# Sorted-expert stage of a two-block transformer kernel: rows scattered without their bias copy, the bias added by a one-hot matmul per tile

## Chip, cores and metric

One core of one Trainium2 chip runs the whole program in one launch. The metric is the device time of that launch in microseconds (us). All data is 32-bit float unless a row says otherwise.

## What is computed

The input x has 4 sequences of 512 rows of 256 numbers. Two blocks follow each other, each an attention and a feed-forward part, each part with a residual and a layer norm. The change lies in the last part, a mixture of 8 experts where each row goes to its best expert only:

```python
logits = jnp.einsum('bsh,he->bse', x, Wg)
probs = jax.nn.softmax(logits, axis=-1)
onehot = jax.nn.one_hot(jnp.argmax(probs, axis=-1), E)
combine = onehot * probs
y = jnp.einsum('bsh,ehd->bsed', x, W) + b
out = jnp.einsum('bsed,bse->bsd', y, combine)
...
x = _layernorm(x + out)
```

So a row x with expert e and probability p becomes layernorm(x + p * (x @ W[e] + b[e])).

## The kernel before, in words

The rows of x lie in SBUF as 16 tiles of 128 rows (NT = 16, D = 256, E = 8). The program is a sequence of blocks; in a block each engine has its own list of instructions in the order written, and all order between engines is by semaphores. Between blocks all engines meet. Only the last two blocks are touched.

`phase_out_proj` (lines 905 to 1043) is the output projection of the second attention. Per tile it transposes, multiplies by W, adds the residual, normalises (`ln`) and writes the result into `g.XR[:, c, 0:D]`; then it makes the gate logits. Beside this, SP fills the scratch tensor `sorted_scratch` in HBM with zeros (line 927, from a tile of zeros that POOL fills at line 1043) and loads the routing constants (line 928), the expert biases (929) and the expert weights (931). The scratch has NTS = 23 tiles of 128 rows: 16 tiles of real rows, and 7 more because each expert's rows begin on a tile of their own.

`phase_moe` (lines 2056 to 2259) has two halves. The front half finds for each row its expert and its slot in the sorted order: a chain of small DVE operations (lines 2206 to 2235) with three matmuls of PE between (2101 to 2106). Its result is `slot`. The row that is scattered has XW = 514 numbers: x (256), x plus p*b[e] (256), p, and the row's number. To make the second part, DVE multiplies the one-hot choice by p (2223, `moe_combine`), PE transposes that (2111), ACT copies it out (2155), PE multiplies each tile's 8 x 128 piece by the bias matrix (2118), and DVE adds the product to x (2238, semaphore `xb_ok`). POOL scatters each tile by an indirect DMA (2187) once `xb_ok` has counted it. PE then runs NFILL = 10 matmuls whose results nobody reads (2121).

The back half is the loop over the 23 sorted tiles. SP and ACT load them (2093, 2159) when all 16 scatters have landed (`sorted_st`). In tile t PE transposes the rows (2131), ACT copies them to SBUF (2165), PE reads the tile's expert number (2135) and multiplies by that expert's weights (2140, an f32 matmul of 128 x 256 is two passes, so four for the two halves of D), DVE computes p * product + (x + p*b[e]) (2250), then the layer norm: statistics (871, 875) on DVE, root (881) on ACT, 885 and 891 on DVE, the application (897) on ACT, which is issued four tiles late. POOL scatters the finished tile to the output (2192). PE's order is transpose(0), then for each t transpose(t+1), product(t). ACT's order is copy(t), root(t-2), application(t-4).

Of the kernel before, what the change touches and what calls it, by code (L numbers as in the profile page):

```python
# [13 lines left out]
ALU = mybir.AluOpType  # L14
# [2038 lines left out]
ROUTE = list(itertools.accumulate((0, NT, E * E, NTS, NT, P)))  # L2053


def phase_moe(nc, g):
# [3 lines left out]
    with ExitStack() as ctx:  # L2060
# [4 lines left out]
        lim, below, tile_no, row_no, before = (rt[:, ROUTE[i]:ROUTE[i + 1]] for i in range(5))  # L2065
# [31 lines left out]
        @block.tensor  # L2097
        def _(pe):
            pe.wait_ge(gt, 6)
            pe.wait_ge(g.route_ld, 16)  # L2100
# [33 lines left out]
            def product(t):
                e = pe.value_load(expert[0:1, t:t + 1], min_val=0, max_val=E - 1)
                if t >= 2:
                    pe.wait_ge(u_ok, t - 1)
                pe.wait_ge(t_sb, t + 1)
                for k in range(KD):
                    last = nc.tensor.matmul(ps[:, 4 + t % 2, 0:D], xT[:, t % 2, k, :], We[:, k, bass.ds(e, 1), :].rearrange("p e n -> p (e n)"), start=(k == 0), stop=(k == KD - 1))  # L2140
                last.then_inc(y_ps, 1)

            sortedT(0)
            for t in range(NTS):
                if t + 1 < NTS:
                    sortedT(t + 1)
                product(t)

        @block.scalar
        def _(act):  # L2150
            act.wait_ge(gt, 3)
            nc.scalar.activation(pr[:, :, :], lg[:, :, :], ACT.Exp).then_inc(ex_ok, 1)
            for q in range(NG):
                act.wait_ge(ct_ps, q + 1)
                nc.scalar.copy(cT[:, q * G4:(q + 1) * G4, :], ps[0:E, 2 + q, :].rearrange("p (c m) -> p c m", c=G4)).then_inc(ct_sb, 1)
# [4 lines left out]
            for t in range(NTS + 4):  # L2160
# [7 lines left out]
                if 4 <= t:  # L2168
# [3 lines left out]
                    ln.apply_act(act, s, yo[:, s % 4, :], xs[:, s, D:2 * D])  # L2172

        @block.gpsimd
        def _(pool):
# [4 lines left out]
            nc.gpsimd.tensor_copy(XR[:, :, 2 * D + 1], row_no).then_inc(id_ok, 1)  # L2180
# [4 lines left out]
            for c in range(NT):  # L2185
                pool.wait_ge(xb_ok, c + 1)
# [9 lines left out]
        def _(dve):  # L2196
# [25 lines left out]
            step(nc.vector.reciprocal(XR[:, :, 2 * D], sm[:, :]))  # L2222
            step(nc.vector.tensor_tensor(cb[:, :, :], oh[:, :, :], bcast(XR[:, 0, 2 * D:2 * D + 1], [[XW, NT], [0, E]]), ALU.mult))
# [19 lines left out]
            nc.vector.tensor_copy(expert[:, :], ef[:, :]).then_inc(expert_ok, 1)  # L2243

            for t in range(NTS + 3):
                if t < NTS:
                    dve.wait_ge(x_ld[load_of[t]], 16)
                    nc.vector.tensor_scalar(row[:, t:t + 1], xs[:, t, 2 * D + 1:2 * D + 2], -1.0, float(2 * B * N), ALU.mult, ALU.add).then_inc(row_ok, 1)
                    dve.wait_ge(y_ps, t + 1)
                    nc.vector.scalar_tensor_tensor(out=xs[:, t, D:2 * D], in0=ps[:, 4 + t % 2, 0:D], scalar=xs[:, t, 2 * D:2 * D + 1], in1=xs[:, t, D:2 * D], op0=ALU.mult, op1=ALU.add).then_inc(u_ok, 1)  # L2250
                if 3 <= t:
                    ln.rstd(dve, t - 3)
                if t < NTS:
                    dve.wait_ge(u_ok, t + 1)
                    ln.stats(dve, t, xs[:, t, D:2 * D])
# [84 lines left out]
def consts():  # L2340
# [15 lines left out]
                                 2 * B * N - (N * (q // R) + R * np.arange(NT)[None, :] + q % R), q < k], 1).astype(np.float32),  # L2356
# [37 lines left out]
```

## Time and profile before

| | us |
|---|---|
| median of three runs (lowest, highest) | 1075.17 (1071.95, 1082.6) |
| the execution that was profiled | 1075.17 |
| its span in the trace | 1073.4 |
| first instruction of `phase_moe` | 985.67 |
| first expert tile on PE | 1021.81 |
| last output scatter begins | 1067.96 |

The profile comes from one execution. Times in it count from the start of the span; the execution's time is 1.77 us longer than the span. A busy share is an average over stages with different limits, so what the change touches is read from the last 130 us alone: the chain of waits says what ended last there, and the timeline says when each engine did what.

### The profile page before, as it was taken

The page shows a single profiled execution, that of the slowest core. Times are in us where ns is not written, and L with a number is a line of the kernel's source. Part 1 is how long each engine was busy: PE and PEld are TensorE (multiplying, and loading weights), DVE is VectorE, ACT ScalarE, POOL GpSimd, SP SyncE. Part 2 cuts the span into 40 slices and gives each one's busy share as a digit, 9 for nine tenths or more (in the row PEclk, how much of TensorE's full clock was granted, in tenths as well). Part 3 has the DMA queues.
Part 4 walks back from the last instruction along what each step waited for, and adds up shares of the span by engine and source line. Part 5 has one row for each costly group of instructions (what it writes and reads, how often), then busy time and mean ns, then how long its engine had stood idle before and what let it go on. Part 6 is the DMA issues. An engine that isn't in the chain of part 4 may idle for free. (4 is left out here: it accounts for less than half of the span.)

```text
span 1073.4 us, 21548 instructions
## 1 busy us (share of the span) xinstructions
PE 917.8 (86%) x7991; PEld 599.4 (56%) x7991; DVE 610.8 (57%) x2052; ACT 462.5 (43%) x1050; POOL 287.4 (27%) x538
## 2 busy tenths in 40 slices
PE   6865906899969999998999899969899999988874
PEld 3544906777735555546986355534365555467453
DVE  1873794555547777736333635450377777366354
ACT  2563602000005656663232876463256666645054
POOL 1770311455512333330001200000023333340535
PEclk9995556655558999999688999869789999998788
DMA  5055443412200432002000000000000000083461
GB/s 120 4 115 123 133 157 114 95 40 80 62 18 1 95 125 60 2 1 89 1 1 22 6 0 1 1 1 1 1 1 1 2 2 2 1 213 99 160 255 48
DMA packets 54432, 60.42 MB, mean 56 GB/s; under 512 B 9049, under 2 KB 40247, under 8 KB 54072
## 3 DMA queue, kind: packets, MB, share of 16 engines
q1 hardware_dynamic: 43976, 44.31, 15.5%
q10 hardware_dynamic: 7488, 6.85, 2.4%
q0 software_dynamic: 2864, 7.89, 2.1%
q8 instruction: 64, 1.05, 0.4%
q14 instruction: 40, 0.33, 0.1%
HBM read 29.75 MB, written 25.99 MB: 52 GB/s over the span
## 5 line engine op out<-in xcount | busy, mean ns | idle before, releaser
L816 DVE CUSTOM_DVE_ANT_0 l_masked_scores<-psum,mask_q_rows 128x384 bf16<-128x384 f32 (+3 forms) x512 | 225.0, 488 | 77.0 <-PE psum L763 76.2
L838 ACT ACTIVATE l_probs<-psum 128x512 f32<-128x512 f32 (+1 forms) x384 | 186.3, 527 | 150.7 <-PE psum L749 150.0
L851 POOL TENSOR_SCALAR_AFFINE_SELECT l_probs<-l_probs 128x256 f32<-128x256 f32 x256 | 101.0, 406 | 380.9 <-ACT l_probs L838 380.7
L763 PE MATMUL psum<-kb_heads,q_heads 32*128 32x384 f32 (+3 forms) x512 | 109.4, 510 | 10.7 <-DVE l_neg_max_rows L805 8.7
L763 PE MATMUL psum<-l_k_heads,l_q_heads 32*128 32x384 f32 (+3 forms) x512 | 109.4, 509 | 4.6 <-DVE l_neg_max_rows L805 2.7
L749 PE MATMUL psum<-l_q_and_max,l_k_heads 32*128 32x256 f32 (+3 forms) x512 | 112.4, 472 | 0.0
L749 PE MATMUL psum<-l_q_and_max,kb_heads 32*128 32x256 f32 (+3 forms) x512 | 112.3, 472 | 0.0
L781 PE MATMUL psum<-l_probs,rows_32k 128*32 128x512 f32 (+3 forms) x1024 | 97.6, 459 | 2.9 <-POOL l_probs L851 2.9
L749 PEld LDWEIGHTS psum<-l_q_and_max,l_k_heads 32*128 32x128 f32 x512 | 59.0, 188 | 52.0 <-ACT l_probs L838 42.4
L749 PEld LDWEIGHTS psum<-l_q_and_max,kb_heads 32*128 32x128 f32 x512 | 58.9, 188 | 52.0 <-ACT l_probs L838 42.3
L641 POOL TENSOR_TENSOR v_new_and_ones<-v_and_k_rows 32x128 f32<-32x128 f32 x128 | 54.8, 445 | 49.7 <-DVE v_and_k_rows L618 46.0
L763 PEld LDWEIGHTS psum<-kb_heads,q_heads 32*128 32x128 f32 x512 | 53.4, 199 | 21.0 <-DVE l_neg_max_rows L805 8.9
L590 PE MATMUL psum<-eye_and_state,kT 32*128 32x64 f32 x1024 | 62.6, 416 | 2.5 <-PEq L46 1.5
L763 PEld LDWEIGHTS psum<-l_k_heads,l_q_heads 32*128 32x128 f32 x512 | 53.3, 198 | 15.6 <-DVE l_neg_max_rows L816 6.3
L618 DVE TENSOR_TENSOR v_and_k_rows<-psum,own_columns 128x512 f32<-128x512 f32 x64 | 44.2, 691 | 30.4 <-PE psum L590 30.4
L590 PEld LDWEIGHTS psum<-eye_and_state,kT 32*128 32x128 f32 x1024 | 56.7, 317 | 8.0 <-issue 7.9
L838 ACT ACT_TABLE_LOAD x2 | 2.6, 1283 | 115.9 <-PEq L46 115.9
L456 PE MATMUL psum<-rows_32k,v_and_k_rows 128*32 128x128 f32 x448 | 18.5, 339 | 35.5 <-DMA rows_32k<-inverse_scratch 35.5
L597 PE MATMUL psum<-v_and_k_rows,kb_slot_rows 128*32 128x64 f32 x992 | 40.1, 311 | 6.5 <-DVE v_and_k_rows L618 6.5
L816 DVE DVE_READ_ACCUMULATOR2_ANT l_neg_max_rows<- 128x1 f32 x512 | 42.5, 83 | 0.0
L1970 POOL TENSOR_TENSOR x_rows<-x_rows,last_gamma_beta 128x256 f32<-128x256 f32 x16 | 11.6, 727 | 114.0 <-PE psum L1656 114.0
L781 PEld LDWEIGHTS psum<-l_probs,rows_32k 128*32 128x32 f32 x1024 | 21.8, 110 | 31.7 <-issue 19.2
(351 smaller groups left out, 1704.2 us busy)
## 6 DMA issues: line engine op xcount, KB each, us to landing
sorted_scratch<-l1p_zeros SPq DMA_DIRECT2D x23, 257.0 KB, 6.7
gram_scratch<-rows_32k SPq DMA_DIRECT2D x4, 1024.0 KB, 4.7
rows_32k<-v_new_and_ones SPq DMA_DIRECT2D x64, 64.0 KB, 2.6
x_rows<-in_L_attn_x_dram SPq DMA_DIRECT2D x16, 128.0 KB, 7.1
heads_scratch<-rows_32k SPq DMA_DIRECT2D x2, 1024.0 KB, 5.4
heads_scratch<-q_kb_T SPq DMA_DIRECT2D x2, 1024.0 KB, 5.7
inverse_scratch<-block_inv SPq DMA_DIRECT2D x2, 1024.0 KB, 4.1
q_heads<-heads_scratch SPq DMA_DIRECT2D x2, 1024.0 KB, 7.0
```

Source lines behind the costliest of these rows:

```text
L456: last = nc.tensor.matmul(ps[SLOT * j:SLOT * j + SLOT, u % 4, (2 * cc + q) * P:(2 * cc + q + 1) * P], g.VK[:, u % NP * 2 + cc, 4 * (2 * x ...
L590: last = nc.tensor.matmul(ps[:, 4 * f + j, WB * q:WB * (q + 1)], UW[r, 2 * f + q, c, :], IS[r, f, q, :, :].rearrange("p b e -> p (b e)"), ...
L597: last = nc.tensor.matmul(ps[SLOT * j:SLOT * j + SLOT, 4 * f, 2 * WB + WB * q:2 * WB + WB * (q + 1)], g.KBP[:, c, 4 * (2 * f + q) + j, :], ...
L618: nc.vector.tensor_tensor(VA[:, s % NV, f, :, :, :, :].rearrange("p j q b e -> p j q (b e)"), ps[:, 4 * f:4 * f + 4, 0:2 * WB].rearrange(" ...
L641: last = nc.gpsimd.tensor_tensor(out[:, f, :, :, :], v0, v1, ALU.add)
L749: mm = nc.tensor.matmul(ps[:, e_bank(G, u, i), o:o + w], KT(b, gq)[r, kb * P:(kb + 1) * P], QM[r, G % 2, kb * P:N], start=True, stop=True)
L763: mm = nc.tensor.matmul(ps[:, row_bank(G, u, i), o:o + w], QT(b, gq)[r, t * P:(t + 1) * P], KT(b, gq)[r, 0:w], start=True, stop=True)
L781: last = nc.tensor.matmul(ps[SLOT * j:SLOT * j + SLOT, PV_BANK, kb * P:N], va(b, kb, 4 * gq + j), PT[:, G % 2, j, o:o + w], start=(kb == 0 ...
L816: last = nc.vector.tensor_tensor_reduce(out=junk[:, ROW_AT[G, u] % 2, i, o:o + w], in0=ps[:, row_bank(G, u, i), o:o + w], in1=g.maskq[:, N ...
L838: nc.scalar.activation(PT[:, G % 2, 2 * (u % 2) + i, o:o + w], ps[:, e_bank(G, u, i), 0:w], ACT.Exp, scale=SCALE).then_inc(x_ok, 1)
L851: last = nc.gpsimd.affine_select(out=d, in_=d, pattern=[[0, 2], [1, P]], compare_op=ALU.is_ge, fill=0.0, base=0, channel_multiplier=-1)
L1970: nc.gpsimd.tensor_tensor(g.X[:, c, :], g.X[:, c, :], g.gb_last[:, 1, :], ALU.add).then_inc(xb_ok, 1)
```

## The change

It has five parts.

1. The scattered row is 258 numbers instead of 514: x, p and the row's number. The copy of x with its bias is gone, with all that made it: `moe_combine`, 16 transposes and 16 bias matmuls of PE, 4 copies of ACT, 16 additions of DVE, and POOL's wait for `xb_ok`.
2. The bias is added in the expert loop. DVE makes a one-hot `own_expert` (8 x 23) after the expert numbers; PE multiplies it, each column repeated 128 times, by the bias matrix as the first matmul of the tile's accumulation, so that the sum x @ W[e] + b[e] is made in PSUM. The vector operation then multiplies by p and adds x, in place.
3. The matmuls whose results nobody reads are 24 instead of 10, and stand right behind the slot matmuls.
4. The scratch is smaller by half and is zeroed by 6 larger transfers instead of 23; they are issued behind the weight loads instead of ahead of them, and POOL fills the tile of zeros (989 columns instead of 514) after its fourth addition instead of its first.
5. One column more of constants, the partition's number.

```diff
-            sp.wait_ge(zero_ok, 1)
-            for i in range(NZERO):
-                sp.dma_start(bass.AP(tensor=g.sorted_d.tensor, offset=g.sorted_d.offset + i * P * ZW, ap=[[ZW, P], [1, ZW]]), zero[:, :]).then_inc(g.zero_st, 16)
             sp.dma_start(g.route[:, :], g.route_d).then_inc(g.route_ld, 16)
...
+            sp.wait_ge(zero_ok, 1)
+            for i in range(NZERO):
+                sp.dma_start(bass.AP(tensor=g.sorted_d.tensor, offset=g.sorted_d.offset + i * P * ZW, ap=[[ZW, P], [1, ZW]]), zero[:, :]).then_inc(g.zero_st, 16)
...
-                if c == 0:
+                if c == 3:
                     nc.gpsimd.memset(zero[:, :], 0.0).then_inc(zero_ok, 1)
...
-XW = 2 * D + 2
+XW = D + 2
-NZERO, ZW = NTS, XW
-NFILL = 10
+NZERO = 6
+NFILL = 24
+ZW = NTS * XW // NZERO
...
-            pe.wait_ge(gt, 13)
             pe.wait_ge(g.we_ld, 16 * (1 + E))
-            for q in range(NG):
-                for j in range(G4):
-                    last = nc.tensor.transpose(ps[0:E, 2 + q, j * P:(j + 1) * P], cb[:, q * G4 + j, :], g.idf[:, :])
-                last.then_inc(ct_ps, 1)
-            for c in range(NT):
-                if c % G4 == 0:
-                    pe.wait_ge(ct_sb, c // G4 + 1)
-                if c >= 2:
-                    pe.wait_ge(xb_ok, c - 1)
-                nc.tensor.matmul(ps[:, 6 + c % 2, 0:D], cT[:, c, :], be[:, :], start=True, stop=True).then_inc(b_ps, 1)
-            pe.wait_ge(xb_ok, NT)
             for i in range(NFILL):
...
+                nc.tensor.matmul(ps[:, 4 + t % 2, 0:D], bcast(own[:, t:t + 1], [[0, P]]), be[:, :], start=True, stop=False)
                 pe.wait_ge(t_sb, t + 1)
                 for k in range(KD):
-                    last = nc.tensor.matmul(ps[:, 4 + t % 2, 0:D], xT[:, t % 2, k, :], We[:, k, bass.ds(e, 1), :].rearrange("p e n -> p (e n)"), start=(k == 0), stop=(k == KD - 1))
+                    last = nc.tensor.matmul(ps[:, 4 + t % 2, 0:D], xT[:, t % 2, k, :], We[:, k, bass.ds(e, 1), :].rearrange("p e n -> p (e n)"), start=False, stop=(k == KD - 1))
...
             for c in range(NT):
-                pool.wait_ge(xb_ok, c + 1)
                 nc.gpsimd.indirect_dma_start(out=g.sorted_d, out_offset=bass.IndirectOffsetOnAxis(ap=slot[:, c:c + 1], axis=0), in_=XR[:, c, :], in_offset=None,
...
-            for c in range(NT):
-                dve.wait_ge(b_ps, c + 1)
-                nc.vector.tensor_tensor(XR[:, c, D:2 * D], XR[:, c, 0:D], ps[:, 6 + c % 2, 0:D], ALU.add).then_inc(xb_ok, 1)
...
+            nc.vector.tensor_scalar(own[:, :], ef[0:E, :], expert_no[0:E, :], None, ALU.is_equal).then_inc(expert_ok, 1)
...
-                    nc.vector.scalar_tensor_tensor(out=xs[:, t, D:2 * D], in0=ps[:, 4 + t % 2, 0:D], scalar=xs[:, t, 2 * D:2 * D + 1], in1=xs[:, t, D:2 * D], op0=ALU.mult, op1=ALU.add).then_inc(u_ok, 1)
+                    nc.vector.scalar_tensor_tensor(out=xs[:, t, 0:D], in0=ps[:, 4 + t % 2, 0:D], scalar=xs[:, t, D:D + 1], in1=xs[:, t, 0:D], op0=ALU.mult, op1=ALU.add).then_inc(u_ok, 1)
```

PE at the start of `phase_moe`, before: the slot matmuls, then the transposes and the bias matmuls, then the unread matmuls (psum<-expert_w,identity).

```order
L2106 MATMUL psum<-moe_choices_so_far,moe_ones 128x120
L2111 MATMUL psum<-identity,moe_combine 8x128 x16
L2118 MATMUL psum<-expert_b,moe_combineT 128x256 x16
L2121 MATMUL psum<-expert_w,identity 128x512 x10
L2131 MATMUL psum<-identity,moe_sorted_rows 128x128 x4
```

The same place, changed:

```order
L2104 MATMUL psum<-moe_choices_so_far,moe_ones 128x120
L2107 MATMUL psum<-expert_w,identity 128x512 x24
L2117 MATMUL psum<-identity,moe_sorted_rows 128x128 x4
L2121 TENSOR_LOAD moe_tile_expert
L2121 ISA x2
L2124 MATMUL psum<-expert_b,moe_own_expert 128x256
L2127 ISA
L2127 MATMUL psum<-expert_w,moe_sorted_T 128x256
L2127 ISA
L2127 MATMUL psum<-expert_w,moe_sorted_T 128x256
```

Between the slot matmuls and the transposes of the first two tiles only unread matmuls are left, and each tile has one matmul more, between the read of its expert number and its two products.

SP in the block of the output projection, before and changed:

```order
-L927 DMA sorted_scratch<-l1p_zeros 128x514 x23
-L928 DMA routing_consts<-in_route_dram 128x247
-L929 DMA expert_b<-in_L_ffn_b_dram 8x256
-L931 DMA expert_w<-in_L_ffn_W_dram 128x2x256 x8
+L925 DMA routing_consts<-in_route_dram 128x248
+L926 DMA expert_b<-in_L_ffn_b_dram 8x256
+L928 DMA expert_w<-in_L_ffn_W_dram 128x2x256 x8
+L931 DMA sorted_scratch<-l1p_zeros 128x989 x6
```

The zeros moved behind the ten loads, and are 6 transfers.

## Rows read from the trace of the kernel before

**Rows 1.** The chain that ended last: start us, length us, what.

```profile
990.40 3.25 PE psum L2111 x16
...
996.09 10.31 PE psum L2118 x24
...
1006.89 10.58 PE psum L2121 x20
1017.47 4.34 issue
```

**Rows 2.** Timeline of the front half: start us, length us, instruction, [idle before <-releaser].

```profile
989.78 0.29 DVE L2223 TENSOR_TENSOR moe_combine<-moe_choice,rows_and_choice 128x128 f32<-128x128 f32 x1
...
992.24 0.17 DVE L2235 CAST moe_slot_int<-moe_slot 128x16 int32<-128x16 f32 x1
...
994.31 0.85 DVE L2238 TENSOR_TENSOR rows_and_choice<-rows_and_choice,psum 128x256 f32<-128x256 f32 x2 [1.90 <-PE psum L2118]
...
995.72 1.07 POOL L2187 DMA_INDIRECT sorted_scratch<-rows_and_choice,moe_slot_int  x1 [9.43 <-DVE rows_and_choice L2238]
...
1015.02 0.97 POOL L2187 DMA_INDIRECT sorted_scratch<-rows_and_choice,moe_slot_int  x1 [0.30 <-issue]
...
1018.16 2.93 SPq L2093 DMA_DIRECT2D moe_sorted_rows<-sorted_scratch  x6
```

**Rows 3.** DMA issues, last 190 us: count, size each, us to landing.

```profile
moe_sorted_rows<-sorted_scratch SPq DMA_DIRECT2D x2, 257.0 KB, 4.0
...
out_dram<-moe_out_rows,moe_row_int POOLq DMA_INDIRECT x23, 2.4
sorted_scratch<-rows_and_choice,moe_slot_int POOLq DMA_INDIRECT x16, 3.1
...
gate_w<-in_L_ffn_Wg_dram SPq DMA_DIRECT2D x1, 8.0 KB, 1.6
```

**Rows 4.** Windows of 1 us: PE, PEld, DVE, ACT, POOL busy, clock, DMA, GB/s.

```profile
993.00:994.00 1.00, 1.00 (x6) 0.62 (x5) 0.00 (x0) 0.89 (x2) 0.00 (x0) 0.83 0.00 0
1020.00:1021.00 1.00, 0.00 (x0) 0.00 (x0) 0.00 (x0) 0.00 (x0) 0.00 (x0) 0.83 0.87 306
1027.00:1028.00 1.00, 1.00 (x6) 0.93 (x5) 0.70 (x2) 0.85 (x3) 0.00 (x0) 0.76 1.02 380
```

**Rows 5.** Timeline of PE over the second to fifth expert tiles.

```profile
1025.31 1.92 PE L2140 MATMUL psum<-expert_w,moe_sorted_T 128*128 x4
...
1027.02 0.61 PE L2131 MATMUL psum<-identity,moe_sorted_rows 128*128 128x128 f32 x2
...
1028.55 1.03 PE L2140 MATMUL psum<-expert_w,moe_sorted_T 128*128 x4
...
1029.41 0.38 PE L2131 MATMUL psum<-identity,moe_sorted_rows 128*128 128x128 f32 x2
...
1029.63 1.03 PE L2140 MATMUL psum<-expert_w,moe_sorted_T 128*128 x4
```

**Rows 6.** Timeline of one round of two tiles in the steady loop.

```profile
1042.03 1.13 PE L2140 MATMUL psum<-expert_w,moe_sorted_T 128*128 x4 [0.71 <-ACT moe_sorted_T L2165]
...
1043.19 0.48 DVE L2250 SCALAR_TENSOR_TENSOR moe_sorted_rows<-psum,moe_sorted_rows 128x256 f32<-128x256 f32 x1 [0.86 <-PE psum L2140]
...
1044.06 0.14 DVE L891 SCALAR_TENSOR_TENSOR moeln_neg_mean_rstd<-moeln_mean_var,moeln_rstd 128x1 f32<-128x1 f32 x1
...
1044.30 0.60 ACT L897 ACTIVATE moe_out_rows<-moe_sorted_rows,moeln_neg_mean_rstd,moeln_rstd 128x256 f32<-128x256 f32 x1 [1.01 <-DVE moeln_neg_mean_rstd L891]
...
1044.80 0.35 ACT L2165 COPY moe_sorted_T<-psum 128x256 f32<-128x256 f32 x1
...
1045.40 1.13 PE L2140 MATMUL psum<-expert_w,moe_sorted_T 128*128 x4 [0.71 <-ACT moe_sorted_T L2165]
```

**Rows 7.** Waits at the end of `phase_out_proj`: total us, times, longest.

```profile
POOL moe_order L2177 <- POOLq L46: 30.0, 1, 30.0
...
SPq L908 <- PEq L908: 13.8, 1, 13.8
```

More of the change, by code:

```diff
@@ L2048 @@
 NTS = NT + E - 1
-XW = 2 * D + 2
+XW = D + 2
 LOADS = [(t, 1) for t in range(4)] + [(t, 2) for t in range(4, 12, 2)] + [(12, 4), (16, 4), (20, 3)]
-NZERO, ZW = NTS, XW
-NFILL = 10
-ROUTE = list(itertools.accumulate((0, NT, E * E, NTS, NT, P)))
+NZERO = 6
+NFILL = 24
+ZW = NTS * XW // NZERO
+ROUTE = list(itertools.accumulate((0, NT, E * E, NTS, NT, P, 1)))
 def phase_moe(nc, g):
@@ L2064, in phase_moe @@
         We, be, XR, rt = g.We, g.be, g.XR, g.route
-        lim, below, tile_no, row_no, before = (rt[:, ROUTE[i]:ROUTE[i + 1]] for i in range(5))
+        lim, below, tile_no, row_no, before, expert_no = (rt[:, ROUTE[i]:ROUTE[i + 1]] for i in range(6))
         lg, pr, oh = sb("logits", [P, NT, E]), sb("exps", [P, NT, E]), sb("choice", [P, NT, E])
@@ L2071, in phase_moe @@
         te, expert = sb("tiles_past", [P, NTS, E]), sb("tile_expert", [P, NTS], I32)
-        ef = sb("tile_expert_f", [P, NTS])
-        cb, cT = sb("combine", [P, NT, E]), sb("combineT", [E, NT, P])
-        ct_ps, ct_sb, b_ps, xb_ok = sem("combineT_psum"), sem("combineT_sbuf"), sem("bias_psum"), sem("bias_added")
+        ef, own = sb("tile_expert_f", [P, NTS]), sb("own_expert", [E, NTS])
         order, ones = sb("order", [P, E]), sb("ones", [P, P])
@@ L2099, in _ @@
             pe.wait_ge(gt, 6)
-            pe.wait_ge(g.route_ld, 16)
             nc.tensor.matmul(ps[:, 0, 0:NT * E], before, oh[:, :, :].rearrange("p c e -> p (c e)"), start=True, stop=False)
@@ L2106, in _ @@
             nc.tensor.matmul(ps[:, 0, E:NT * E], ones[:, :], run[:, 0, 0:NT - 1, :].rearrange("p c e -> p (c e)"), start=False, stop=True).then_inc(pre_ps, 1)
-            pe.wait_ge(gt, 13)
             pe.wait_ge(g.we_ld, 16 * (1 + E))
-            for q in range(NG):
-                for j in range(G4):
-                    last = nc.tensor.transpose(ps[0:E, 2 + q, j * P:(j + 1) * P], cb[:, q * G4 + j, :], g.idf[:, :])
-                last.then_inc(ct_ps, 1)
-            for c in range(NT):
-                if c % G4 == 0:
-                    pe.wait_ge(ct_sb, c // G4 + 1)
-                if c >= 2:
-                    pe.wait_ge(xb_ok, c - 1)
-                nc.tensor.matmul(ps[:, 6 + c % 2, 0:D], cT[:, c, :], be[:, :], start=True, stop=True).then_inc(b_ps, 1)
-            pe.wait_ge(xb_ok, NT)
             for i in range(NFILL):
                 nc.tensor.matmul(ps[:, 6 + i % 2, :], g.idf[:, :], We[:, i % 2, 0:2, :].rearrange("p e n -> p (e n)"), start=True, stop=True)
-            pe.wait_ge(expert_ok, 1)
+            pe.wait_ge(expert_ok, 2)
             def sortedT(t):
@@ L2152, in _ @@
             nc.scalar.activation(pr[:, :, :], lg[:, :, :], ACT.Exp).then_inc(ex_ok, 1)
-            for q in range(NG):
-                act.wait_ge(ct_ps, q + 1)
-                nc.scalar.copy(cT[:, q * G4:(q + 1) * G4, :], ps[0:E, 2 + q, :].rearrange("p (c m) -> p c m", c=G4)).then_inc(ct_sb, 1)
             act.wait_ge(sorted_st, 16 * NT)
@@ L2171, in _ @@
                         act.wait_ge(out_st[s % 4], 16 * (s // 4))
-                    ln.apply_act(act, s, yo[:, s % 4, :], xs[:, s, D:2 * D])
+                    ln.apply_act(act, s, yo[:, s % 4, :], xs[:, s, 0:D])
         @block.gpsimd
@@ L2179, in _ @@
             pool.wait_ge(g.route_ld, 16)
-            nc.gpsimd.tensor_copy(XR[:, :, 2 * D + 1], row_no).then_inc(id_ok, 1)
+            nc.gpsimd.tensor_copy(XR[:, :, D + 1], row_no).then_inc(id_ok, 1)
             pool.wait_ge(g.zero_st, 16 * NZERO)
@@ L2221, in _ @@
             step(nc.vector.tensor_reduce(sm[:, :], pr[:, :, :], AX.X, ALU.add))
-            step(nc.vector.reciprocal(XR[:, :, 2 * D], sm[:, :]))
-            step(nc.vector.tensor_tensor(cb[:, :, :], oh[:, :, :], bcast(XR[:, 0, 2 * D:2 * D + 1], [[XW, NT], [0, E]]), ALU.mult))
+            step(nc.vector.reciprocal(XR[:, :, D], sm[:, :]))
             dve.wait_ge(cnt_ps, 1)
@@ L2247, in _ @@
                     dve.wait_ge(x_ld[load_of[t]], 16)
-                    nc.vector.tensor_scalar(row[:, t:t + 1], xs[:, t, 2 * D + 1:2 * D + 2], -1.0, float(2 * B * N), ALU.mult, ALU.add).then_inc(row_ok, 1)
+                    nc.vector.tensor_scalar(row[:, t:t + 1], xs[:, t, D + 1:D + 2], -1.0, float(2 * B * N), ALU.mult, ALU.add).then_inc(row_ok, 1)
                     dve.wait_ge(y_ps, t + 1)
-                    nc.vector.scalar_tensor_tensor(out=xs[:, t, D:2 * D], in0=ps[:, 4 + t % 2, 0:D], scalar=xs[:, t, 2 * D:2 * D + 1], in1=xs[:, t, D:2 * D], op0=ALU.mult, op1=ALU.add).then_inc(u_ok, 1)
+                    nc.vector.scalar_tensor_tensor(out=xs[:, t, 0:D], in0=ps[:, 4 + t % 2, 0:D], scalar=xs[:, t, D:D + 1], in1=xs[:, t, 0:D], op0=ALU.mult, op1=ALU.add).then_inc(u_ok, 1)
                 if 3 <= t:
@@ L2254, in _ @@
                     dve.wait_ge(u_ok, t + 1)
-                    ln.stats(dve, t, xs[:, t, D:2 * D])
+                    ln.stats(dve, t, xs[:, t, 0:D])
                 if 3 <= t:
@@ L2355, in consts @@
         "route": np.concatenate([np.tile(P * np.arange(NT), (P, 1)), np.tile(np.tril(np.ones((E, E)), -1).reshape(1, -1), (P, 1)), np.tile(np.arange(NTS), (P, 1)),
-                                 2 * B * N - (N * (q // R) + R * np.arange(NT)[None, :] + q % R), q < k], 1).astype(np.float32),
+                                 2 * B * N - (N * (q // R) + R * np.arange(NT)[None, :] + q % R), q < k, q], 1).astype(np.float32),
         "ones": np.ones((1, N), np.float32),
```

## The prediction, made before the changed kernel ran

> **What bounds the kernel now.** The span is 1073.4 us, and the profiled execution took 1075.17 us, which is also the median of the three runs. Everything ahead of the last two blocks is left as it is, so I read only the end of the trace. The chain of waits came first. From the slots on it runs through PE: the bias matmuls for 10.31 us, the unread matmuls for 10.58 us, then 4.34 us that it calls "issue" [rows 1]. The reader should not take the unread matmuls for the bound. The timeline shows what ran beside them: POOL begins one scatter of 16 after another, from 995.72 to 1015.02 us, one every (1015.02 - 995.72) / 15 = 1.29 us, with 0.97 us of work and a gap of 0.30 us, and SP sends the loads of the sorted tiles at 1018.16 us, when the last scatter has landed [rows 2]. So the front half is bound by POOL's 16 scatters, between the start of the first and the landing of the last. The "issue" on PE is the wait for these loads: the first transpose begins at 1017.47 + 4.34 = 1021.81 us, 3.65 us behind the issue of the loads.
>
> Then comes the loop. It is no engine's busy time but a ring of waits, and each turn serves two tiles: product at 1042.03 us, DVE's residual at 1043.19, its last layer-norm step at 1044.06, ACT's application at 1044.30, behind it in ACT's order the copy at 1044.80, and the product two tiles on at 1045.40 [rows 6]. That is 3.37 us for two tiles. Over the last us of the wait for loads, and the first tiles, the clock matters: it fell between 1020 and 1021 us, about 3.2 us after the last unread matmul, and rose again between 1027 and 1028 us [rows 4]. A share of 0.83 in a window of 1 us is full rate (2.4 GHz) for 0.66 of it and half rate (1.2 GHz) for the rest, so the fall was at 1020.66, and by the same sum (0.76) the rise at 1027.48 us, 5.67 us after the first transpose.
>
> **Part by part.**
>
> *Start of the scatters.* POOL's first scatter follows DVE's first addition, which ends at 994.31 + 0.43 = 994.74 us. The slots are there at 992.24 + 0.17 = 992.41 us [rows 2], and after the change nothing else is waited for: 2.33 us less. The DVE operation `moe_combine` (0.29 us and its step to the next, 0.33 us in all) lies in the chain to the slots and goes too. The 0.98 us from the release to the start of the scatter stay. Sum: 2.7 us earlier. The bounds are 2.3 (if the next step then waits for the count matmul) and 2.7. The 16 additions, transposes and copies themselves lay beside POOL's pace, so they give nothing more.
>
> *Pace of the scatters.* Rows half as long, and one wait less per scatter. The gap of 0.30 us is the same where the addition had long been done [rows 2], so I take nothing. The ends: the whole gap gone, 15 x 0.30 = 4.5 us, and nothing lost, as no work is added on POOL.
>
> *Landing of the last scatter.* Rows of 2056 bytes land in 3.1 us; the output scatter, with rows of 1024 bytes, in 2.4 us [rows 3]. I take 0.7 us less; the ends are 0 and 1.0.
>
> *Landing of the first load.* 257 KB took about 3.65 us here (median of such loads 4.0), and 8 KB took 1.6 us [rows 3]. The ends for 129 KB are 0 and 2.0 us less. All loads together moved at 380 GB/s [rows 4], at which 129 KB are 0.34 us; I take 0.3, as the rest of a small transfer seems fixed. A rule speaks against both landings together. The Trainium skill (DMA: Bandwidth & Descriptors, "Anatomy of one DMA") says that a DMA costs a constant of some 2 us and its bytes only at about 436 GB/s; worked out from that page, 129 to 132 KB less is an estimate of 0.3 us for each of the two, 0.6 us instead of my 1.0.
>
> So the first transpose begins 2.7 + 0.7 + 0.3 = 3.7 us earlier, at 1018.1 us.
>
> *The unread matmuls.* 24 of them are 48 passes. They start where the slot matmuls end, at 990.40 us [rows 1], at half rate. In the run before, PE was dense from there too, and the clock rose in the window from 993 us (0.83, so at 993.34) [rows 4]. A pass of 512 columns is 0.43 us at full and 0.85 us at half rate (twice the passes of 256 columns below): 2.9 us at half rate are 3.5 passes, and 44.5 x 0.43 = 19.1 us bring the end to 1012.5 us. They end 5.6 us before the first transpose, where it was 4.3 us, so they are hidden, but the first tiles still run at half rate. The Trainium skill (TensorE: Matmul & The Clock Gate, "HAM oscillation") warns of such gaps, behind which the array starts throttled again; by it the longer fill buys nothing here, and the trace agrees, since 4.3 us were already enough for the fall.
>
> *The bias matmul in the loop.* It is not in the trace before in this place. Two passes of 256 columns are half a product. At half rate a product took 1027.02 - 1025.31 = 1.71 us up to the next transposes; at full rate 1029.41 - 1028.55 = 0.86, with the two transposes 0.22 more, 1.08 us per tile [rows 5]. So the bias costs 0.43 us, or 0.85 at half rate. In the steady loop two tiles need 2 x 1.08 + 2 x 0.43 = 3.0 us of PE in a turn of 3.37 us. The bias matmul stands before the wait for ACT's copy, in PE's idle time (0.71 us per turn shown [rows 6], the rest lies in restarts), so I take nothing for it; the ends are 0 and 0.43 per tile.
>
> In the first tiles there is no such room. Count from the first transpose. Before, the product of tile 3 began at 1028.55 - 1021.81 = 6.74 us and that of tile 4 at 7.82 us [rows 5]. Now: two pairs of transposes at half rate 0.86, one bias 0.85, so tile 0's product at 1.71 us; a tile at half rate takes 1.71 + 0.43 + 0.85 = 2.99 us, so tile 1 at 4.70; if the rise comes again at 5.67 us, the remaining 2.02 us of half-rate work take 1.01 us, and tile 2 is at 6.7; at 1.08 + 0.43 = 1.51 us per tile, tile 3 is at 8.2 and tile 4 at 9.7 us. That is 1.5 and 1.9 us later than before. The ring of waits hands this on unchanged: the last tile (22) hangs on tile 4. The loop loses 1.9 us; the ends are 0.4 (the rise comes early) and 11.2 (below).
>
> *The moved zeros and weights.* SP was done 13.8 us before PE let it pass the end of the block, and POOL 30.0 us [rows 7]. 3.0 MB of zeros instead of 6.1 and a memset of some 1.0 us instead of 0.5 cannot outlast that, and the weights come earlier than before. No cost. If that cover were gone, the transfers would show at the front one for one.
>
> Sum: 1075.17 - 3.7 + 1.9 = 1073.4 us.
>
> **The rivals.**
>
> *A. Landings do not shrink.* What is fixed in them dominates. For it speaks that 8 KB still took 1.6 us, against it the 0.7 us between the two scatters. The time is 1075.17 - 2.7 + 1.9 = 1074.4 us.
>
> *B. PE becomes the bound of the loop.* The bias matmul stands ahead of the product on an in-order engine. If each tile pays it in full, 3 x 0.85 + 20 x 0.43 = 11.2 us, the time is 1075.17 - 3.7 + 11.2 = 1082.7 us, slower than before. It decides from the point where PE has less than 0.86 us to spare in a turn of 3.37 us. For it speaks that only 0.71 us are shown as idle; against it that PE did a tile in 1.08 us when nothing held it.
>
> *C. The first tiles run at full rate.* If the clock has not fallen when the loads land, or rises at once, tile 0's product is at about 0.9 us and tile 3 at 0.9 + 3 x 1.51 = 5.4, 1.3 us earlier than before: 1075.17 - 3.7 - 1.3 = 1070.2 us. Against it speaks the longer gap.
>
> *D. Half rate lasts longer*, about 9 us. Then tile 3 is at 1.71 + 3 x 2.99 = 10.7 us, 4.0 us later: 1075.17 - 3.7 + 4.0 = 1075.5 us.
>
> **How the numbers follow.** The forecast gets 0.55, A 0.15, B, C and D 0.10 each. The point is 1073.4 us. The range, 1067.5 to 1080.5 us, takes in A, C, D, half of B's price, the unclaimed part of POOL's gaps, and the spread of the runs before (1071.95 to 1082.6). Within 1%, 10.7 us, is about what a measurement of this kernel can tell from no change. All cases lie within it; for what no case names I leave 0.04 for faster by more, 0.05 for slower by more, and 0.91 for the same.
>
> **What would show it right or wrong.** Right: the first scatter at about 993.0 us, the pace of 1.28 us kept, a landing of about 2.4 us, the first transpose near 1018 us at half rate, the product of tile 3 about 8.2 us behind it, and a turn of 3.37 us. A turn of 3.7 us or more is B; a granted clock of 1.00 over the first tiles is C. The forecast is wrong if the scatters' pace changes or the stage of the output projection gets another length.

## The result, and the profile after

The changed kernel took 1114.97 us (median of 4 runs, 1111.47 to 1121.18) where the kernel before took 1075.09 (4 runs, 1071.95 to 1082.6). The ratio is 1.037, 95% interval 1.029 to 1.044: slower by 3.7%, outside the range of 1067.5 to 1080.5 us. The profiled execution took 1117.35 us, its span is 1115.6. Every ratio in this document leaves out the executions more than 1.5% above the fastest of the same kernel, while medians and ranges leave out none.

The spans are split at three points that both traces have: POOL's first `moe_order` memset (start of `phase_moe`), and DVE's first and last `moe_row_int`, one per tile.

| us | before | after | difference |
|---|---|---|---|
| ahead of `phase_moe` | 985.7 | 989.0 | +3.3 |
| to the first tile's row numbers | 36.1 | 31.8 | -4.3 |
| from the first to the last tile's row numbers | 39.7 | 80.7 | +41.0 |
| from there to the end | 12.0 | 14.1 | +2.1 |
| span | 1073.4 | 1115.6 | +42.2 |

The front half gained what was forecast and a little more. The loop doubled. Of the 3.3 us ahead, 2.9 lie in front of the blocks that were changed, and such a shift differs from run to run.

The chain that ended last, after (start us, length us, what), answers [rows 1]:

```profile
993.76 21.88 PE psum L2107 x48
1015.64 5.21 issue
1020.85 1.09 PE psum L2117 x4
1021.94 1.21 PE psum L2124 x2
1023.15 2.01 PE psum L2127 x4
1025.59 1.15 PE psum L2124 x2
1026.73 2.01 PE psum L2127 x4
...
1073.27 2.01 PE psum L2127 x4
```

The reader should see that after the wait of 5.21 us nothing but PE stands in it, tile after tile, where before the loop went from PE to DVE, ACT and POOL and back. L2124 is the new bias matmul, L2127 the product, L2117 the transposes.

The timeline of the front half, after, answers [rows 2]:

```profile
989.02 0.33 POOL L2161 MEMSET moe_order<- 128x1 f32 x8 [30.12 <-POOLq L46]
...
996.53 1.08 POOL L2170 DMA_INDIRECT sorted_scratch<-rows_and_choice,moe_slot_int  x1 [6.89 <-DVE moe_tile_expert_f L2220]
...
1015.87 0.98 POOL L2170 DMA_INDIRECT sorted_scratch<-rows_and_choice,moe_slot_int  x1 [0.30 <-issue]
1018.33 2.85 SPq L2092 DMA_DIRECT2D moe_sorted_rows<-sorted_scratch  x6
...
1020.78 0.15 DVE L2228 TENSOR_SCALAR moe_row_int<-moe_sorted_rows 128x1 int32<-128x1 f32 x1 [23.86 <-DMA moe_sorted_rows<-sorted_scratch]
...
1020.85 1.09 PE L2117 MATMUL psum<-identity,moe_sorted_rows 128*128 128x128 f32 x4 [5.21 <-issue]
```

The pace of the scatters is (1015.87 - 996.53) / 15 = 1.29 us, as before. From the last scatter to the issue of the loads it is 2.46 us (3.14 before), and from there to the first transpose 2.52 us (3.65 before).

Windows of after, columns as in [rows 4]:

```profile
1020.00:1021.00 1.00, 0.15 (x1) 0.18 (x2) 0.15 (x1) 0.00 (x0) 0.00 (x0) 0.54 1.06 339
...
1022.00:1060.00 38.00, 38.00 (x85) 22.69 (x86) 11.80 (x54) 10.99 (x29) 5.94 (x7) 0.50 0.25 82
1060.00:1106.00 46.00, 43.49 (x97) 25.38 (x95) 16.33 (x83) 13.73 (x39) 12.57 (x13) 0.50 0.09 29
```

This is where the loss lies. The granted clock fell in the wait for the loads, as before, but did not come back: it is 0.50 (1.2 GHz) to the end of the loop, although PE is busy for 38.00 of 38 us. Before, it was full from 1027.48 us on.

One tile on PE and PEld in the timeline of after, answers [rows 5, 6]:

```profile
1025.51 0.50 PEld L2124 LDWEIGHTS psum<-expert_b,moe_own_expert 8*128 8x128 f32 x2 [0.33 <-issue]
1025.52 1.22 PE L2124 MATMUL psum<-expert_b,moe_own_expert 8*128 8x256 f32 x2
...
1026.66 1.35 PEld L2127 LDWEIGHTS psum<-expert_w,moe_sorted_T 128*128 128x128 f32 x4 [0.65 <-issue]
1026.66 2.08 PE L2127 MATMUL psum<-expert_w,moe_sorted_T 128*128 x4
...
1028.53 0.63 PE L2117 MATMUL psum<-identity,moe_sorted_rows 128*128 128x128 f32 x2
...
1029.10 1.22 PE L2124 MATMUL psum<-expert_b,moe_own_expert 8*128 8x256 f32 x2
```

A tile takes 1029.10 - 1025.52 = 3.58 us: 1.14 from bias to product, 1.87 to the transposes, 0.57 to the next bias. The forecast for half rate was 2.99 us. The weight load of the 8-row bias begins 0.33 us after the one before it has ended, that of the product 0.65 us; these pauses were not in the forecast.

The waits of after, answer to [rows 7]:

```profile
POOL moe_order L2161 <- POOLq L46: 30.1, 1, 30.1
...
SPq L908 <- PEq L908: 22.1, 1, 22.1
```

SP and POOL wait at the end of `phase_out_proj` as long as before or longer, so the moved zeros are not what the end of that block waits for.

What I had overlooked stands in the trace of before. Windows over its 8-row bias matmuls (from 996 us) and the unread full-row ones behind them:

```profile
996.00:997.00 1.00, 0.92 (x4) 0.65 (x4) 0.58 (x2) 0.00 (x0) 0.80 (x1) 0.88 0.00 0
...
998.00:1006.00 8.00, 8.00 (x20) 4.70 (x18) 3.80 (x9) 0.00 (x0) 5.95 (x7) 0.50 0.52 198
...
1011.00:1020.00 9.00, 6.47 (x16) 2.54 (x14) 0.00 (x0) 0.00 (x0) 3.89 (x4) 1.00 0.48 158
```

The clock fell while PE was busy nearly all the time with matmuls of an 8-row operand, and came back at about 1010.4 us, 3.5 us after the unread full-row matmuls had begun (1006.89 us [rows 1]).

Two stretches of the same trace, far ahead of the changed blocks, warn against reading this as a matter of rows alone:

```profile
240.00:280.00 40.00, 37.61 (x764) 30.91 (x760) 23.97 (x48) 0.00 (x0) 22.59 (x51) 0.50 0.29 75
...
840.00:880.00 40.00, 40.00 (x408) 22.11 (x407) 31.02 (x134) 25.14 (x54) 12.84 (x33) 1.00 0.01 1
```

In the first, PE runs 32-row matmuls of 64 columns, and others with 128 rows and 32 columns of weights, and the clock is 0.50. In the second, the attention, most of its matmuls also have 32 rows, with 128 to 512 columns, several of them side by side in the array, and the clock is 1.00.

### The profile page after: what moved, and what is told of

Same layout as the page of the kernel before. It is cut to its first block and busy times, and to the rows that moved or that the text cites. A ratio compares the mean times of both kernels' runs of the same rounds, so it can differ in the third digit from the quotient of the medians.

```text
span 1115.6 us, 21541 instructions
## 1 busy us (share of the span) xinstructions
PE 963.5 (86%) x8017; PEld 620.8 (56%) x8017; DVE 603.6 (54%) x2036; ACT 460.2 (41%) x1046; POOL 288.6 (26%) x538
## 5 line engine op out<-in xcount | busy, mean ns | idle before, releaser
L618 DVE TENSOR_TENSOR v_and_k_rows<-psum,own_columns 128x512 f32<-128x512 f32 x64 | 44.2, 692 | 32.5 <-PE psum L590 32.5
L2127 PE MATMUL psum<-expert_w,moe_sorted_T 128*128 x92 | 47.7, 674 | 0.0
L2230 DVE SCALAR_TENSOR_TENSOR moe_sorted_rows<-psum,moe_sorted_rows 128x256 f32<-128x256 f32 x23 | 11.1, 484 | 56.2 <-PE psum L2127 56.2
```

What stands on the lines that cost most here:

```text
L618: nc.vector.tensor_tensor(VA[:, s % NV, f, :, :, :, :].rearrange("p j q b e -> p j q (b e)"), ps[:, 4 * f:4 * f + 4, 0:2 * WB].rearrange(" ...
```

## The experiments

My theory: the bias matmul with its 8 rows in each tile keeps the clock from rising again once it has fallen. Rivals: the matmul costs what it does by its pauses or by its operand of stride zero (a column repeated 128 times), whatever the clock; or the longer gap ahead of the loop alone is the cause. "Loop" below is the time from the first to the last `moe_row_int` in the profiled execution.

| run | median us (runs) | ratio, 95% interval | loop, us | clock in the loop |
|---|---|---|---|---|
| e1 | 1078.76 (10) | 1.001, 0.998 to 1.004 | 44.2 | full |
| e2 | 1074.10 (10) | 0.997, 0.992 to 1.002 | 39.2 | half for 3.4 us |
| e3 | 1075.77 (10) | 0.996, 0.993 to 1.000 | 38.6 | half for 3.4 us |
| e4 | 1114.77 (4) | 1.035, 1.029 to 1.041 | 80.7 | half |
| e5 | 1095.77 (4) | 1.022, 1.016 to 1.029 | 61.3 | half for 37 us |
| e6 | 1124.26 (4) | 1.044, 1.038 to 1.050 | 80.6 | half |
| e7 | 1071.58 (12) | 0.997, 0.993 to 1.000 | 37.8 | full |
| e8 | 1105.72 (1) | one execution, no interval | 68.7 | half for 13 us |
| e9 | 1079.62 (12) | 1.000, 0.995 to 1.004 | 38.3 | full (kernel before) |
| e10 | 1067.55 (6) | 0.989, 0.982 to 0.995 | 37.6 | full |
| e11 | 1072.62 (12) | 0.994, 0.991 to 0.998 | 37.6 | full |
| e12 | 1066.93 (12) | 0.994, 0.991 to 0.998 | 37.5 | full |

Ratios are to the kernel before on the same chip in the same job (e1 to e4, e5 to e8, e9 and e10, e11 and e12 together).

**e1: the gap ahead of the loop closed.** The edit, to the kernel after:

```diff
-NFILL = 24
+NFILL = 30
```

> The changed kernel with 30 unread matmuls instead of 24, so that they end about when the first sorted tile lands and the clock should still be at full rate there. If the half rate is a matter of entry (theory E: from half rate the loop with its bias matmul doesn't climb back, from full rate it would stay), the loop keeps the granted clock at 1.00, a tile takes 1.7 us and the time is 1070 to 1076 us. If the 8-row bias matmul itself holds the clock down (theory R), the clock starts the loop at 1.00, falls to 0.50 within some tiles and stays, a tile takes 3.58 us, and the time is 1105 to 1117 us.

Windows and the timeline of PE and PEld of e1:

```profile
1017.00:1055.00 38.00, 38.00 (x161) 24.97 (x161) 22.88 (x109) 20.04 (x55) 14.57 (x15) 1.00 0.31 105
```

```profile
1045.92 1.13 PE L2127 MATMUL psum<-expert_w,moe_sorted_T 128*128 x4
...
1047.20 0.69 PE L2124 MATMUL psum<-expert_b,moe_own_expert 8*128 8x256 f32 x2
1047.83 1.13 PE L2127 MATMUL psum<-expert_w,moe_sorted_T 128*128 x4
```

```profile
1047.20 0.29 PEld L2124 LDWEIGHTS psum<-expert_b,moe_own_expert 8*128 8x128 f32 x2 [0.17 <-issue]
1047.82 0.73 PEld L2127 LDWEIGHTS psum<-expert_w,moe_sorted_T 128*128 128x128 f32 x4 [0.33 <-issue]
```

With no gap the clock is full from the first tile on and stays, with the bias matmul in place; the time is that of before. So in this loop a clock that is up is held, and one that has fallen does not return. (Under the 8-row matmuls of the kernel before, which had no full-row work between them, it did fall.) A tile is 1047.83 - 1045.92 = 1.91 us, not the 1.7 expected here or the 1.51 of the forecast, and PE is busy for 38.00 of 38 us: PE is the bound at full rate too. Nine of ten runs took 1074.0 to 1084.2 us and one 1120.45, at a mean clock of 0.80 instead of some 0.84: which is what a run looks like whose clock stays down, though it has no trace. The ratio leaves it out. The median is above the 1070 to 1076 us expected.

**e2: the same bias matmul with full rows.** The one-hot and the biases are filled with zeros to 128 rows; the result is the same.

```diff
+            sp.wait_ge(be_ok, 1)
+            sp.dma_start(g.be[0:E, :], g.d["L1_ffn_b"]).then_inc(g.we_ld, 16)
...
+            nc.gpsimd.memset(g.be[:, :], 0.0).then_inc(be_ok, 1)
...
-sb("own_expert", [E, NTS])
+sb("own_expert", [128, NTS])
...
+            nc.vector.tensor_scalar(own[:, :], ef[0:128, :], expert_no[0:128, :], None, ALU.is_equal).then_inc(expert_ok, 1)
...
-("expert_b", [E, D])
+("expert_b", [128, D])
```

> The changed kernel with the one-hot and the bias matrix filled up with zeros to 128 rows: as many matmuls and columns, but all rows of the array take part. POOL fills the bias tile with zeros first (below 0.5 us, hidden). Theory R (few rows): the weight loads run ahead again, a tile at half rate takes 3.0 us instead of 3.58, the clock rises within 6 us of the first transpose, later tiles take 1.7 us, time 1072 to 1077 us. Theory W (any third matmul per tile makes PE the bound and keeps the rate down) and theory S (the column repeated by a stride of zero does it): the clock stays at 0.50 and the time is above 1100 us.

Windows of e2:

```profile
1025.00:1027.00 2.00, 1.58 (x5) 1.27 (x5) 0.00 (x0) 0.49 (x2) 0.00 (x0) 0.58 0.90 217
1027.00:1029.00 2.00, 2.00 (x8) 1.60 (x7) 0.54 (x2) 0.15 (x1) 0.00 (x0) 0.57 1.06 344
1029.00:1060.00 31.00, 31.00 (x156) 24.21 (x155) 22.90 (x110) 19.86 (x55) 14.61 (x16) 1.00 0.28 94
```

The clock fell as in after and was full again 3.4 us later (0.58 and 0.57 are full rate for 0.32 and 0.28 of 2 us). The matmuls are as many, of the same columns and in the same place; only the rows of the bias operands differ, and the ratio is 0.997 instead of 1.037.

**e3: no bias matmul.** The bias is left out of the computation, so the time is that of the loop without it.

```diff
-nc.tensor.matmul(ps[:, 4 + t % 2, 0:D], bcast(own[:, t:t + 1], [[0, P]]), be[:, :], start=True, stop=False)
```

> The changed kernel without the bias matmul in the loop, so the bias is left out of the result; all else of the change stands. All theories that blame this matmul: the clock rises as before, a tile takes 1.7 us, and the time is 1075 less 3.7, about 1071 us (1068 to 1076). If something else of the change (the longer fill, the narrower rows) keeps the clock down, the loop stays at 0.50 and takes about 2.1 us per tile, time near 1083 us.

Windows of e3:

```profile
1027.00:1029.00 2.00, 1.88 (x7) 1.30 (x6) 0.00 (x0) 0.75 (x2) 0.00 (x0) 0.50 0.96 260
1029.00:1031.00 2.00, 2.00 (x11) 1.56 (x10) 1.02 (x4) 0.80 (x2) 0.00 (x0) 0.79 1.04 350
1031.00:1062.00 31.00, 25.01 (x117) 18.19 (x114) 22.59 (x113) 19.26 (x55) 15.49 (x16) 1.00 0.29 97
```

The clock fell and rose again. PE is busy for 25.01 of 31 us, so the loop is a ring of waits as before. That e2 with its bias matmul is only 0.6 us longer in the loop says that a matmul of full rows is nearly hidden.

**e4: an ordinary operand.** The one-hot is written out 128 times, with no stride of zero.

```diff
+nc.vector.tensor_copy(own_rep[:, :, :], bcast(own[:, :], [[1, NTS], [0, P]]))
-bcast(own[:, t:t + 1], [[0, P]]), be[:, :]
+own_rep[:, t, :], be[:, :]
```

> The changed kernel with the one-hot columns written out 128 times by one more DVE copy (about 3 us, beside the scatters), so that the bias matmul reads its 8-row operand with an ordinary stride. Theory S (stride of zero): the clock rises in the loop, time 1071 to 1077 us. Theory R (few rows) and theory E (entry at half rate): no difference to the changed kernel, clock 0.50 to the end, a tile 3.58 us, time 1108 to 1120 us.

A window of e4, in mid-loop:

```profile
1023.00:1060.00 37.00, 37.00 (x84) 21.96 (x83) 12.09 (x58) 11.16 (x30) 6.82 (x7) 0.50 0.14 48
```

The loop is 80.7 us, the clock 0.50 to its end: the stride is not the cause.

**e5 and e6: 64 and 32 rows.** As e2, with 64 (e5) or 32 (e6) in place of 128.

> The changed kernel with one-hot and bias matrix filled up to 64 rows, half of the array. Theory R in its graded form (the clock follows how many rows of the array work over time): between the 8-row and the 128-row kernel, so the clock should rise here too, perhaps later, time 1074 to 1085 us. In its form of weight loads (an operand with fewer rows than the array keeps the next load from running ahead, which puts pauses around each bias matmul, and the pauses keep the clock down): the pauses of 0.33 and 0.65 us at half rate stay as with 8 rows, and if they are the cause the clock stays at 0.50, above 1100 us.

> The same with 32 rows, a quarter of the array. Graded form: nearer to 8 rows, so the clock stays at 0.50 (1108 to 1120 us) or rises only in some runs. Form of weight loads: as with 8 and 64 rows, a tile takes 3.58 us at half rate.

Windows of e5, then of e6:

```profile
1018.00:1054.00 36.00, 35.73 (x80) 21.32 (x80) 10.85 (x49) 9.89 (x27) 5.83 (x6) 0.50 0.25 83
1054.00:1057.00 3.00, 3.00 (x11) 1.75 (x10) 1.56 (x9) 1.05 (x3) 0.77 (x1) 0.80 0.13 44
1057.00:1075.00 18.00, 18.00 (x76) 11.95 (x76) 11.38 (x58) 9.86 (x28) 8.81 (x10) 1.00 0.16 55
```

```profile
1031.00:1070.00 39.00, 38.79 (x86) 23.23 (x87) 11.79 (x54) 10.89 (x29) 6.67 (x7) 0.50 0.25 79
```

With 64 rows the clock rose, but 37 us into the loop; with 32 it did not. The pauses are those of 8 rows in both (0.33 and 0.65 us at half rate; at full rate, at the end of e5, 0.17 and 0.33), so 8, 32 or 64 rows make no difference to them. With the same pauses the clock rose at 64 rows and not at 32, so the pauses alone do not decide it. The four times of e5 (1092 to 1107 us, at mean clocks of 0.819 to 0.831) lie above the 1074 to 1085 us expected. Why the rise came just there in e5 the traces do not show.

**e7: full rows and no gap.** e2 with NFILL = 30.

> Both remedies: 128 rows, and 30 unread matmuls. The first tiles run at full rate (granted clock 1.00 over them), a tile takes 1.6 to 1.7 us from the start, so the product of tile 3 is about 5.4 us behind the first transpose instead of about 8. All theories: 2 to 3 us less than the kernel with 128 rows and 24 unread matmuls, no run near 1120 us, 1071 to 1075 us, ratio to before 0.995 or less.

Timeline of PE in e7:

```profile
1030.17 0.69 PE L2127 MATMUL psum<-expert_b,moe_own_expert 128*128 128x256 f32 x2
...
1031.91 0.60 PE L2127 MATMUL psum<-expert_b,moe_own_expert 128*128 128x256 f32 x2
...
1033.43 0.68 PE L2127 MATMUL psum<-expert_b,moe_own_expert 128*128 128x256 f32 x2
```

Waits of PEld in e7, then in e1 (total us, times, longest), over the loop:

```profile
PEld psum L2130 <- issue: 3.0, 10, 0.4
PEld psum L2127 <- issue: 0.8, 1, 0.8
```

```profile
PEld psum L2127 <- issue: 7.6, 23, 0.3
PEld psum L2124 <- issue: 4.7, 23, 0.8
```

In e1 the loads of the product (L2127 there) and of the bias (L2124) paused in each of the 23 tiles, 12.3 us together; in e7 the product's (L2130) in ten and the bias's (L2127) once, 3.8 us. A tile of e7 takes 1.74 or 1.52 us, at full rate from the first; the lower is the 1.51 of the forecast. The expectation of 2 to 3 us less than e2 was missed: the loop is 1.4 us shorter, and both ratios are 0.997.

**e8: full-row work beside the 8 rows.** The kernel after with one more unread matmul per tile, of 128 rows and 512 columns.

```diff
+nc.tensor.matmul(ps[:, 6 + t % 2, :], g.idf[:, :], We[:, t % 2, 0:2, :].rearrange("p e n -> p (e n)"), start=True, stop=True)
 nc.tensor.matmul(ps[:, 4 + t % 2, 0:D], bcast(own[:, t:t + 1], [[0, P]]), be[:, :], start=True, stop=False)
```

> The changed kernel (8 rows) with one more unread matmul of 128 rows and 512 columns per tile, ahead of the bias matmul. If the mere presence of the 8-row matmul in the loop keeps the clock down (theory R, strict): the clock stays at 0.50, a tile takes 3.58 + 1.71 = 5.3 us, time about 1157 us. If it is the share of time in which all 128 rows work (graded; here 3.85 of 5.3 us instead of 2.14 of 3.58 at half rate): the clock rises within the first tiles, then a tile takes about 1.9 + 0.86 = 2.8 us, time 1095 to 1105 us.

Windows of e8:

```profile
1021.00:1034.00 13.00, 12.19 (x25) 6.55 (x26) 1.80 (x7) 2.82 (x6) 0.00 (x0) 0.50 0.71 225
1034.00:1035.00 1.00, 1.00 (x2) 0.00 (x0) 0.61 (x3) 0.54 (x2) 0.00 (x0) 0.71 0.00 0
1035.00:1090.00 55.00, 55.00 (x199) 30.26 (x198) 23.38 (x115) 19.61 (x56) 17.47 (x18) 1.00 0.10 34
```

More work per tile, and this one execution is shorter than the median of after (1105.72 us against 1114.97): the clock rose 13 us into the loop. So in this execution the 8-row matmul did not hold the clock down by merely being there: with more full-row work beside it the rise came. The time is just above the 1095 to 1105 us expected.

**e9: the kernel before with its gap closed.** NFILL = 15 instead of 10 in the kernel before.

> The kernel before with 15 unread matmuls instead of 10, so that they end about when its first sorted tile lands; nothing else. If the half rate over the first tiles costs what the trace says, the clock stays at 1.00 there and about 2 to 3 us go: 1072 to 1074 us beside 1075 to 1077, ratio 0.997 to 0.999. This separates the share of the clock in the first tiles from what the narrower rows give. If it is the same as before or slower, the gain of the kernel with 128 rows and 30 unread matmuls is all from the front half.

The ratio is 1.000 (0.995 to 1.004): the gain that I expected did not show. The loop is 1.4 us shorter in the trace (38.3 against 39.7), with a granted clock of 1.00 from its first tile on; so small a difference is within the interval. So the half-rate first tiles of before cost little. This loop is also the one to hold e1 and e7 against, since all three are at full rate from the first tile: 38.3 us without a bias matmul, 37.8 with one of 128 rows (e7), 44.2 with one of 8 rows (e1). At full rate the loss of some 6 us is that of the short operand, with its pauses; the matmul itself adds nothing that shows.

**e10 to e12: the zeros ahead of the weights again.** e7 with the zeros and their memset where the kernel before has them, and a wait of PE for the constants.

```diff
-                if c == 3:
+                if c == 0:
                     nc.gpsimd.memset(zero[:, :], 0.0).then_inc(zero_ok, 1)
...
+            pe.wait_ge(g.route_ld, 16)
```

> The kernel with 128 rows and 30 unread matmuls, with the zeros issued ahead of the weight loads again, and the tile of zeros filled after POOL's first addition (PE waits for the routing constants again). The forecast said that this move costs and gives nothing, since SP and POOL wait for PE at the end of the block: within 1 us of the kernel with 128 rows and 30 unread matmuls, 1070 to 1074 us. If the move matters (transfers that disturb the start of the block), 3 us or more between the two.

e10 came out at 0.989, from four of its six executions (one of the others took 4257.98 us, for a reason that nothing here shows), e7 in another job at 0.997, and their stages have the same lengths (41.2 us of output projection, 31.9 us to the first tile, 37.8 and 37.6 us of loop). So both were run once more on one chip: e11 is e7, e12 is e10.

> The kernel of 128 bias rows and 30 unread matmuls once more, beside the next one. My theory: both differ from before by the front half alone (31.9 us instead of 36.1 from the start of phase_moe to the first transpose), and their loops (37.8 and 37.6 us instead of 39.7) are alike, so both come out 4 to 6 us under before, a ratio of 0.994 to 0.997. Rival: the zeros behind the weights cost something in the output projection; then this one is again near 0.997 and the next near 0.989.

> The same kernel with the zeros ahead of the weight loads, once more, on the same chip as the one above. My theory: the same ratio as above within the uncertainty (0.994 to 0.997), since its stages have the same lengths in the traces (41.2 us of output projection, 31.9 us to the first transpose, 37.6 us of loop). Rival: the order of the zeros is worth 8 us, the ratio is 0.989 again, and some stage of the trace is shorter by that.

Both have 0.994 (0.991 to 0.998), so e12 agrees with the theory. The averages of the twelve times are 1071.5 us (e11) and 1068.3 us (e12), 3.2 us apart with a standard error of 1.6, so that a gain of a few us from the old order of the zeros is neither shown nor excluded. The profiled executions speak against it: they are 12.1 us apart, and 11.5 of these lie ahead of the output projection, where nothing was edited.

From POOL's first operation in `phase_out_proj` to the end of the span, the part that was edited, before takes 129.2 us, e7 123.4, e11 124.0 and e12 123.4. So the change with full rows and 30 unread matmuls gains 5 to 6 us there; over the whole kernel the ratios say 0.3% (e7, whose interval ends at 1.000) and 0.6% (e11), some 3 to 6 us.

## Why the prediction was wrong

*What bounds before, the front half: right in its mechanism, one term too small.* The slots, the first scatter, the pace and the landings moved as said. Forecast 3.7 us, measured 4.3. The start of the scatters gave 2.54 (forecast 2.7), the last landing 0.68 (0.7), the first load 1.13 (0.3, between the ends 0 and 2.0). Rival A is out. By the Trainium skill (DMA: Bandwidth & Descriptors, "Anatomy of one DMA", a section on the DMAs that POOL issues, as the scatters are; the load is SP's) the estimate was 0.3 us for the last landing and for the first load; the trace has 0.68 and 1.13, and the measurement decides.

*The unread matmuls: right.* They end 5.21 us before the first transpose (forecast 5.6), and the first tiles ran at half rate as said.

*The moved zeros: no sign that it was wrong.* See the waits above, and e11 beside e12, which leave a few us open.

*The step that failed: "if the rise comes again at 5.67 us".* I took the moment of the rise from the loop before and set it into a loop with another mix of matmuls. It did not come within the loop at all. e2 and e3 show the rise back after 3.4 us at half rate when the 8-row matmul has full rows or is gone, e4 clears the stride, e1 shows that the same matmul does not bring the clock down in this loop once it is up. The signs were there: [rows 1] have 10.31 us for 24 passes of bias matmuls (x24), 0.43 us a pass, which is what I had for both passes of one at full rate, so PE did them at half rate; and the windows of before show the clock falling under them. I read the windows of the rises and not those between. So it took both: a wait ahead of the loop in which the clock fell, as before, and the 8-row matmul in it. The Trainium skill (TensorE: Matmul & The Clock Gate, "What's actually happening") says that activity releases the throttle. I took "PE busy" for activity; here PE was busy for 38.00 of 38 us at 0.50, so in this kernel the one does not stand for the other.

*The second term that was mis-sized: a tile on PE.* 2.99 us at half and 1.51 at full rate left out the pauses of the weight loads on both sides of the 8-row operand. Measured: 3.58 and 1.91 us. The Trainium skill (TensorE: Matmul & The Clock Gate, "LDWEIGHTS (loading the stationary operand)") says that a 32x128 load takes as long as a 128x128 one; the duration agrees (0.29 us for two in e1, 0.30 in e7), yet when it begins does depend on the rows, as the waits of e1 and e7 show. By this alone PE is the bound of the loop, and the turn of two tiles at full rate is 3.82 us instead of 3.37: in e1 the loop is 4.5 us longer than before, where the forecast had 1.9, all of it for the first tiles at half rate, and nothing for the steady loop. With full rows that nothing held (e7 against e9).

*The sum.* Of the 41.0 us that the loop lost, 80.7 - 44.2 = 36.5 are the clock (after against e1) and 44.2 - 39.7 = 4.5 are the bias matmul with its pauses at full rate (e1 against before). The front gave 4.3 back. e1 has the 4.5 and the 4.3 and comes out at 1.001, as these two say. The split is between profiled executions, and the 4.5 is a net: before had its first tiles at half rate and e1 had not (e9 puts that at 1.4 us).

*The rivals.* B was right in its mechanism (PE is the bound) and had 11.2 us for it at full rate, too much; D was right in its direction and far too short. Together, and without an end to the half rate, the numbers of the forecast would have given 22 x 2.99 = 65.8 us for the loop, and 1075.17 - 3.7 + 65.8 - 39.7 = 1097.6 us. I never joined the two, and so the range ended at 1080.5.

*What stays open.* What it is that the clock followed: rows decide it where all else is alike (e2, e5, e6), but the 32-row matmuls of the attention ran at 1.00, and e8, where the rise came with 8 rows, is a single execution. Each rise and each time of it comes from one profiled execution per kernel; the mean clocks of the others agree with it (0.79 to 0.81 in after, e4 and e6, 0.82 to 0.83 in e5, 0.83 to 0.85 in e2).

In the profiled executions of e2, e5 and e6 the output projection is 5 us longer (47 instead of 41 to 42). The timeline of e2 has one DVE operation on 128 numbers that lasts 3.93 us while the zeros are written, and PE waits for DVE behind it:

```profile
950.78 4.78 SPq L933 DMA_DIRECT2D sorted_scratch<-l1p_zeros  x6
...
953.69 3.93 DVE L891 SCALAR_TENSOR_TENSOR l1p_neg_mean_rstd<-l1p_mean_var,l1p_rstd 128x1 f32<-128x1 f32 x1
```

It lasts 3.91 us in e5 and 3.93 in e6. In all the other runs the longest such operation lasts 0.58 us, although e7 writes the same zeros in the same place. The cause was not found.

## What to carry to other kernels

Before you move a matmul with few rows into a loop that can start at half rate, look in the trace for a place where such matmuls already run, and read the granted clock there window by window: "busy" does not say that the clock will rise. Fill the operand with zero rows to 128, which costs a memset outside the loop, or let no gap stand ahead of the loop; full rows look the safer of the two, since with the gap alone closed one execution of ten still took 1120.45 us. Where PE is the bound, a stage at half rate can cost nearly double (80.7 us against 44.2 here), so a range must say what happens if it never comes back.

## What the runs showed of the hardware

- With PE busy without a break, the granted clock stayed at 0.50 through the whole loop of some 80 us where the bias matmul had 8 rows (after, e4) or 32 (e6), rose 37 us into the loop with 64 rows (e5), 13 us into it with 8 rows and an additional full-row matmul (e8), and after 3.4 us at half rate with 128 rows or none (e2, e3).
- Once full, it held through the same loop with 8 rows (e1, profiled execution), but under 8-row matmuls with nothing else between them it fell from 1.00 to 0.50 (before, 996 to 998 us).
- A share of busy time near 1 did not tell the clock: 0.50 with PE busy for 37.61 of 40 us, 1.00 with 40.00 of 40, both with many 32-row matmuls (before, at 240 and 840 us).
- Ahead of an operand of 8, 32 or 64 rows, and ahead of the full one behind it, the weight loads paused: 0.17 and 0.33 us at full rate, 0.33 and 0.65 at half rate.
- Half the bytes (257 to 129 KB each) took 1.13 us off the first load of the sorted rows, where 129 KB at the 380 GB/s of [rows 4] are 0.34 us.
